# Graph and feed-forward network, second mixing stage: turned-tile copy and low-part subtraction on GpSimd, landed-row signal on SyncE

## The diff under test

The loop that waits for each group's rows and counts up token_have moves from GpSimd to SyncE, where it stands behind the issues of all loads. GpSimd then copies each turned tile into loops and subtracts for the low part; ScalarE and VectorE no longer do. VectorE waits for the low part of five tiles ago before it writes the rest again.

```diff
@@ -1985,6 +1985,9 @@
                         for e, w in enumerate(("L1_gnn_loop_weight", "L1_gnn_evolve_loop_weight")):
                             sp.dma_start(wl[:, :, e * D:(e + 1) * D], a[w].rearrange("(j p) n -> p j n", p=P))\
                                 .then_inc(wl_loaded, 16)
+                        for i in range(NCH):
+                            sp.wait_ge(token_land[i], 32)
+                            sp.sem_inc(token_have, 1)
                         def store(s, dyn):
                             t, q, r = dn.locate(s, dyn, 0)
                             sp.wait_ge(fready, t + 1)
@@ -1996,10 +1999,18 @@
 
                     @block.gpsimd
                     def _(pool):
-
-                        for i in range(NCH):
-                            pool.wait_ge(token_land[i], 32)
-                            pool.sem_inc(token_have, 1)
+                        for s in range(NT + 2):
+                            if s < NT:
+                                t, q, r = dn.locate(s, None, 0)
+                                pool.wait_ge(dn.copied, t + 1)
+                                nc.gpsimd.tensor_copy(loops[:, t, 0:D],
+                                                      dn.xT[:, r, :, :].rearrange("p j n -> p (j n)"))\
+                                    .then_inc(turned_kept, 1)
+                            if s >= 2:
+                                t, q, r = dn.locate(s, None, -2)
+                                pool.wait_ge(mid_ready, t + 1)
+                                nc.gpsimd.tensor_tensor(parts[:, r, 2 + D:2 + 2 * D], rest1[:, r, :],
+                                                        parts[:, r, 2:2 + D], ALU.subtract).then_inc(fready, 1)
 
                     @block.vector
                     def _(dve):
@@ -2040,26 +2051,20 @@
 
                             t, q, r = at
                             dve.wait_ge(high_ready, t + 1)
+                            if t >= CH:
+                                dve.wait_ge(fready, t - CH + 1)
+                                hold(dve, "dve")
                             v.tensor_tensor(rest1[:, r, :], dn.psF[:, r % 2, 0:D], parts[:, r, 2 + 2 * D:T1],
                                             ALU.subtract).then_inc(dn.used, 1)
 
-                        def lows(at):
-
-                            t, q, r = at
-                            dve.wait_ge(mid_ready, t + 1)
-                            v.tensor_tensor(parts[:, r, 2 + D:2 + 2 * D], rest1[:, r, :], parts[:, r, 2:2 + D],
-                                            ALU.subtract).then_inc(fready, 1)
-
                         for s in range(-LEAD, NT + 2):
                             t = s + LEAD
-                            prior, last = (dn.locate(s, None, d) for d in (-2, -1))
+                            last = dn.locate(s, None, -1)
                             if t == CH:
                                 finish(0)
                             if t < NT:
                                 dve.wait_ge(token_have, t // CH + 1)
                                 mix(t, 0)
-                            if prior is not None:
-                                lows(prior)
                             if t < NT:
                                 dve.wait_ge(mixed, t * 2 + 1)
                                 mix(t, 1)
@@ -2114,9 +2119,6 @@
                                 nc.scalar.activation(parts[:, r, 2 + 2 * D:T1], dn.psF[:, r % 2, 0:D], ACT.Copy)\
                                     .then_inc(high_ready, 1)
 
-                                nc.scalar.activation(loops[:, bass.ds(t, 1), 0:D].rearrange("p a n -> p (a n)"),
-                                                     dn.xT[:, r, :, :].rearrange("p j n -> p (j n)"), ACT.Copy)\
-                                    .then_inc(turned_kept, 1)
                         ready_table(act, ACT.Sqrt)
                         for s in range(-3, NT + 2):
                             step(s, None)
```

## What the kernel has to compute

```python
x = x + _L0_ffn_ref(_layernorm(x, axis=-1)[None], ...)[0]    # top 2 of 16 experts, weighted sum
x = x + _L1_gnn_ref(_layernorm(x, axis=-1), L1_gnn_rel_emb, L1_gnn_weight_neighbor, L1_gnn_a, ...)

# within _L1_gnn_ref, h is the normalised x
loop_message = jnp.where((in_deg > 0)[:, None], h @ loop_weight, h @ evolve_loop_weight)
msg = (h[src] + rel_e) @ weight_neighbor * alpha
agg = jax.ops.segment_sum(msg, dst, num_segments=n)
node_repr = jax.nn.relu(agg) + loop_message
```

## Baseline

| | |
|---|---|
| median of 3 runs | 2262.09 us (2261.33 to 2265.59) |
| profiled execution's own time | 2268.41 us |
| its span in the profile | 2266.7 us |
| granted TensorE clock, mean | 0.762 |
| PE, DVE, ACT, POOL busy | 73%, 75%, 47%, 55% |
| the mixing stage, from its first load to the next stage's first instruction | 1348.2 to 1439.2 us |

### One profiled run, no edit

One profiled execution on the slowest core, in us unless ns is written; L12 is line 12 of the kernel. 1 busy time (PEld: TensorE's weight loads), 2 busy tenths in 40 slices (PEclk: granted clock), 3 DMA queues, 4 the chain that ended last, 5 costly groups with the idle time before them and its releaser, 6 DMA issues. The chain is left out here.

```text
span 2266.7 us, 40456 instructions
## 1 busy us (share of the span) xinstructions
PE 1654.8 (73%) x9301; PEld 1162.9 (51%) x9301; DVE 1705.0 (75%) x4341; ACT 1064.3 (47%) x2858; POOL 1254.9 (55%) x1217
## 2 busy tenths in 40 slices
PE   0578678887777855589999965477777777777188
PEld 0477344444444535489999964233333333334176
DVE  8998777777888767588888727588888888887701
ACT  0275244444444424112222216687878778783231
POOL 0288577777777730136666620477666676660052
PEclk9898776666766555699999987567777677668589
DMA  3012564555544541579999973477677777770332
GB/s 111 2 5 18 130 173 133 133 132 132 133 132 131 130 59 58 172 246 307 306 309 312 293 222 120 151 198 195 190 194 194 193 195 192 192 169 14 102 93 24
DMA packets 212676, 351.09 MB, mean 155 GB/s; under 512 B 45840, under 2 KB 123980, under 8 KB 212588
## 3 DMA queue, kind: packets, MB, share of 16 engines
q0 software_dynamic: 75616, 167.60, 30.2%
q1 hardware_dynamic: 136972, 182.41, 26.2%
HBM read 318.55 MB, written 31.34 MB: 154 GB/s over the span
## 5 line engine op out<-in xcount | busy, mean ns | idle before, releaser
L1164 POOL DMA_INDIRECT e_rows<-table,e_gidx x880 | 839.8, 954 | 312.0 <-issue 268.1
L1227 DVE TENSOR_TENSOR acc<-acc,e_psO 128x260 f32 (+1 forms) x880 | 463.0, 526 | 70.8 <-PE e_psO L1438 24.2
L1438 PE MATMUL e_psO<-e_rows,e_oh 128*128 128x260 f32 x880 | 382.7, 590 | 79.8 <-DVE acc L1227 76.3
L1438 PEld LDWEIGHTS e_psO<-e_rows,e_oh 128*128 128x128 f32 x880 | 224.4, 282 | 179.5 <-DVE acc L1227 130.9
L2266 PE MATMUL e_psO<-e_rows,e_oh 128*128 128x456 bf16 x440 | 217.9, 495 | 107.9 <-DVE acc L1227 106.7
L1319 PEld LDWEIGHTS e_psA<-e_own_of_unit,e_ohT 128*128 128x128 bf16 x880 | 84.1, 101 | 203.1 <-issue 193.5
L1319 PE MATMUL e_psA<-e_own_of_unit,e_ohT 128*128 (+2 forms) x880 | 114.3, 182 | 99.8 <-ACT e_ohT L1271 53.7
L788 POOL DMA_INDIRECT records<-ordered,s_chunk x68 | 119.1, 1752 | 110.6 <-DVE s_chunk L615 80.9
L2166 ACT ACTIVATE away<-iota_b,etype 128x200 bf16<-128x200 bf16 x440 | 165.1, 446 | 0.0
L2268 PE MATMUL e_psO<-e_rows,e_oh 128*128 128x256 bf16 x440 | 160.5, 365 | 0.0
L2267 PE MATMUL e_psO<-e_rows,e_oh 128*128 128x256 bf16 x440 | 160.0, 364 | 0.0
(11 more groups left out here) (441 smaller groups left out, 3738.8 us busy)
## 6 DMA issues: line engine op xcount, KB each, us to landing
hot_run<-in_L_ffn_w_dram SPq DMA_DIRECT2D x107, 512.0 KB, 5.9
XN<-in_L_ffn_w_dram SPq DMA_DIRECT2D x85, 512.0 KB, 5.2
e_edge_row<-edge_rows SPq DMA_DIRECT2D x110, 256.0 KB, 4.0
e_edge_row<-edge_rows SPq DMA_DIRECT2D x110, 128.0 KB, 3.3
e_rows<-table,e_gidx POOLq DMA_INDIRECT x880
table<-frow SPq DMA_DIRECT2D x25, 192.5 KB, 2.3
table<-chunk_steps SPq DMA_DIRECT2D x25, 130.0 KB, 2.2
normed_rows<-Z SPq DMA_DIRECT2D x5, 642.5 KB
```

Source lines behind the costliest of these rows:

```text
L1164: pool.indirect_dma_start(out=rows[:, r, t, 0:width], out_offset=None, in_=table, in_offset=bass.IndirectOffsetOnAxis(ap=gidx[:, r, t:t + ...
L1227: v.tensor_tensor(d, d, psO[:, units * (r % (4 // units)) + j, 0:accw], ALU.add).then_inc(S["added"], 1)
L1438: return pe.matmul(out[:, 0:A0], oh[:, r, t, :], rows[:, r, t, :], start=start, stop=stop)
```

## On the chip

The kernel now needs 0.65% more time.

| | before | after |
|---|---|---|
| median, in the comparison | 2264.84 us (10 runs) | 2279.05 us (9 runs) |
| ratio | | 1.0065 (95% interval 1.005 to 1.008) |
| profiled execution's own time, its span | 2268.41, 2266.7 us | 2279.25, 2277.5 us |
| start of the profile to the mixing stage's first load | 1348.2 us | 1349.0 us |
| first load to first mix | 7.1 us | 17.1 us |

The kernel became 14 us slower, 11 to 18 us by the interval. The two profiled executions differ by 10.8 us: 7.5 in the mixing stage, 2.5 in the edge stage, and 0.9 ahead of both, where no code was changed (each rounded).

The account below looks back on a forecast made before the run. The mixing stage was taken as bound by its start, then by a loop among ScalarE, VectorE and TensorE. Sum: 2262.1 + 10.55 (late start) - 5 (moved work) = 2267.6 us, between 2262.5 and 2272.0.

Parts of the forecast that it names:

- the start of the sum: Whole kernel: 2262.1 us, the figure to which the forecast added 10.55 and from which it took 5.
- The late start: Front of the mixing stage: first mix moves from 1355.25 to about 1365.8, +10.55 us, hardly any won back there.
- The gain of the moved work: Mixing stage: of 10.7 us at most from ScalarE and VectorE, half counted, 5 us, about 1 us per five-tile group.
- that chain: Mixing stage, group boundaries: ScalarE sat 7.1 us in three variance waits, on a chain holding neither moved instruction.
- The rival that all 10.7 us would come back: Mixing stage: ScalarE and VectorE bind nearly everywhere, late start cancelled, 2262 us, not slower; no separate chance given.
- GpSimd's work stays hidden: Mixing stage: copy and subtraction on GpSimd take 1.1 us a tile, under the stage's 2.7.

## Afterwards

### Why the time rose by 14 us and not by 5

The main cause is the place of the signal that a group's rows have landed. SyncE issues thirteen loads first, ten of rows and three of weights, which keeps it until 17.0 us after the first load, though the first group's rows are in after 7; VectorE's first mix moved from 7.1 to 17.1 us after the first load. With the changed kernel's copy and subtraction left on GpSimd and VectorE waiting for the loads itself, the time was 2267.84 us against 2279.05. With only the signal moved to SyncE and nothing else changed, it was 10.4 us over the kernel before (7.0 to 14.0, from 5 runs).

The forecast of 2267.6 us fell 11.4 us short. By the stages of one profile each, about 2.5 us of this is gain that was counted and didn't come, and 2.5 us is a longer edge stage that had no term. Another 2.7 us is the start of the sum, 2262.1 us from 3 runs, where 10 runs gave 2264.84. The late start itself was 0.5 us less than counted, and the rest, 0.9 us ahead of the changed code and 3.4 us that no stage shows, isn't assigned to the change.

**The late start, forecast at 10.55 us, carried to the end.** Right. The first mix moved by 10.0 us against the stage's first load, and so did the square root of group 2 (24.6 us to 34.6), so nothing was won back at the front, as forecast: VectorE hardly waits for rows once it has begun.

**The gain of the moved work, counted as half of 10.7 us, about 1 us for each group.** This is the step that failed. The stage grew by 7.5 us where 10.0 was lost at its start, so 2.5 came back, and most of that goes with TensorE's clock and not with the moved work: 0.8 us is at the stage's end, where the mean granted clock was 0.80 against 0.69, and about 1.0 us is in one period that ran at 0.54 before and at 0.75 after. Some 0.7 us is left for the moved work. It didn't come by group either. In the kernel after, the period from one group's variance to the next was 12.74, 13.49 and 13.48 us, against 14.45, 13.52 and 13.51. With the signal alone moved and every clock at 0.75 as in the kernel after, the periods were 13.43, 13.45 and 13.47: beside these, the moved work shortened one period of three by 0.7 us and the others not at all.

In the times the moved work gave nothing. The kernel with the signal alone moved was 10.4 us over the one before (7.0 to 14.0), and with the work moved as well it was 14 us (11 to 18); with the work moved and the start left early, it was 3 us over (0 to 7), an interval that reaches zero.

ScalarE, relieved of a 429 ns copy per tile, waited 2.3 us for each variance and no longer 1.8. VectorE had waited 8.7 us in three groups, 6.9 of it for the middle parts that its subtraction took and 1.8 for high parts; without the subtraction it waited 7.7 us for high parts alone. The forecast had named that chain (high part, rest, statistics, variance, root) from the waits, and then still counted half of the moved time as if work set the pace. That the chain sets the period is read from these waits and from periods that didn't move; no run shortened the chain itself.

**The rival that all 10.7 us would come back.** It didn't happen. With an early start, three groups took 39.7 us with both parts on GpSimd and 39.3 with neither done at all, against 41.5 before, of which about 1.0 us goes with the slow period, and 40.4 with the signal alone moved. So even the whole removal of the work gives 1.1 us in three groups at like clocks.

**GpSimd's work stays hidden.** Right as to GpSimd: 1.14 us a tile (1.1 was the estimate) under a pace of 2.7. What the forecast left out is that it slows VectorE's instructions beside it, from 473 and 482 ns to 509 and 561 on average, 2.9 us over 50 instructions. Leaving out GpSimd's work took that back and won only some 0.4 us in three groups; that the rest fell into VectorE's waits is likely and not shown. The Trainium skill, "SBUF — State Buffer", section "SBUF: two separate sides", says that a VectorE instruction with two SBUF inputs and a GpSimd instruction that reads SBUF share one pair of ports, and that whichever starts first holds it. By that rule, the trace agrees on who is stretched: a mix that began 0.09 us ahead of a subtraction took its usual 0.48 us and the subtraction 0.93, and one that began 0.02 us behind a copy took 0.65. The Trainium skill has the loser wait for the whole instruction; here the trace differs, and it decides: behind that copy of 0.40 us the mix was longer by 0.17 only.

**What the forecast had no term for.** The edge stage, whose code is the same, took 665.3 us against 662.8. Over eight kernels it took 662.7 to 663.1 us in the three where VectorE still subtracts (the one before, the one with the signal alone moved, the one with the copy alone on GpSimd), 665.3 to 665.8 in the four where it doesn't (in one of them GpSimd has nothing to do either), and 664.3 where 31 one-column memsets were added to VectorE's program besides. So the subtraction on GpSimd isn't needed for it, and the clock isn't the difference, with a mean of 0.70 to 0.72 in this stage in all eight. That the place of the code in VectorE's program does it is a guess. The memsets were to bring the old place back, but the change had made that program 5 instructions shorter (25 subtractions out, 20 signal increments in), so they put the later code 26 instructions behind its old place. Each kernel has one profile, and the cause stays open. Before one small reduction of that stage VectorE's idle time grew by about as much as the stage, from 18.5 to 20.9 us, and the part of it put down to a product of TensorE from 8.4 to 12.7:

```profile
L2179 DVE TENSOR_REDUCE own_sum<-e_psA 128x4 f32<-128x12 f32 x110 | 18.9, 172 | 18.5 <-PE e_psA L1323 8.4 <-issue 3.4
```

before, and after

```profile
L2181 DVE TENSOR_REDUCE own_sum<-e_psA 128x4 f32<-128x12 f32 x110 | 18.9, 172 | 20.9 <-PE e_psA L1323 12.7 <-issue 3.3
```

The stages of the two profiles add up to 10.8 us of the 14.2 between the medians. The profiled execution of the kernel before was itself 3.6 us above its median (2268.41 against 2264.84), and the time ahead of the mixing stage, where the code is one and the same, lay anywhere from 1343.5 to 1350.4 us in the eight profiles. The remaining 3.4 us is thus within what single profiles differ by, and isn't assigned to any part of the change.

### What to carry to other kernels

A signal that an engine passes on stands in that engine's program, so ask when the engine gets there: behind thirteen load issues it came 10 us late, and that outweighed all that the same change could win. Before you count moved work as gain, look for a wait between the two relieved engines in the waits of that stretch; if each already waits for the other once per group, the chain between them may set the period, and here removing 0.85 us of work per tile from the two together left two of three periods where they were. Compare short stretches at like granted clocks: one period of 14 us differed by 1 us between two kernels with the same instructions in it. Try an offload with its side changes taken apart, since waits of VectorE on the loads themselves would have kept the change from costing 11 us.

### What the runs showed of the hardware

In the kernel before, SyncE was held for 0.46 to 0.93 us by the issue of each of the first four loads of 640 KB and for 1.79 to 2.52 us by each of the six later ones, and the stage's thirteen loads kept it for 17 us. Two of these issues:

```profile
1348.62 0.46 SPq L1982 DMA_DIRECT2D acc<-chosen_rows  x1
...
1360.70 2.52 SPq L1982 DMA_DIRECT2D loops<-chosen_rows  x1
```

Busy time by stretch (us, then busy us and count of PE, its weight loads, DVE, ACT and POOL, granted TensorE clock, DMA share, GB/s). ScalarE takes one square root per group of five tiles; the three stretches go from the stage's first load to that of group 2 (the start), from there to that of group 5 (the groups), and on to the next stage (the end). In the kernel before:

```profile
1348.20:1372.70 24.50, 9.57 (x32) 6.90 (x32) 16.40 (x50) 5.19 (x13) 0.00 (x0) 0.64 0.94 300
1372.70:1414.20 41.50, 27.64 (x90) 19.45 (x90) 31.98 (x99) 28.57 (x108) 0.00 (x0) 0.71 0.20 72
1414.20:1439.20 25.00, 14.40 (x44) 10.28 (x45) 11.83 (x38) 15.93 (x62) 0.02 (x1) 0.69 0.22 79
```

and of the changed kernel with VectorE waiting for the loads itself:

```profile
1347.40:1371.90 24.50, 9.48 (x32) 6.84 (x32) 16.47 (x50) 4.95 (x13) 1.27 (x2) 0.64 0.95 300
1371.90:1411.60 39.70, 27.21 (x90) 19.71 (x90) 30.40 (x84) 24.20 (x94) 17.41 (x30) 0.74 0.21 75
1411.60:1434.70 23.10, 11.55 (x44) 8.01 (x45) 8.16 (x28) 12.88 (x52) 9.46 (x19) 0.82 0.24 86
```

The clock figures are means of two levels, 1.2 and 2.4 GHz, the latter being 1. Between 0.74 and 0.87 the clock hardly bears on the groups: the same kernel with 31 memsets added ahead of the stage's work took the same 39.7 us at a mean of 0.84 as at 0.74 here. Below that it does. Of the 24 periods from one group's square root to the next in eight kernels, the three at 0.54 to 0.65 took 14.44 to 14.54 us and the others 12.49 to 13.60. TensorE's product is what a tile's high part waits for, and in one period of the changed kernel its four matmuls took 2.09 us where the granted clock was 0.50 (1397.4 to 1399.6 us) and 1.04 where it was 1.00 (1405.8 to 1408.1):

```profile
1397.48 2.09 PE L296 MATMUL ln_psF<-wn,ln_xT 128*128 128x258 f32 x4 [2.72 <-ACT ln_xT L287]
...
1406.99 1.04 PE L296 MATMUL ln_psF<-wn,ln_xT 128*128 128x258 f32 x4
```

The end of the stage follows the clock too: over the eight kernels it took 24.5 to 25.5 us at 0.68 to 0.72, 24.2 at 0.80, and 23.1 to 23.3 at 0.82, with TensorE busy for 14.4 us at 0.69 and 11.6 at 0.82. This is why a difference of 2 us in the end of the stage isn't credited to a change of code.
